# Two gate/up chunks computed by tokens and turned back, weight copies moved, dummies added

## The edit

Chunks 0 and 1 of gate/up are computed with the tokens as the stationary operand: for each token tile, twelve matmuls with 256 moving weight columns (gate, then up, of both chunks), the first tile's between the two halves of the layer norm. Their gated products come out with tokens on the partitions and are turned back by four transposes after chunk 3. Three dummies stand before each of the two tiles in place of ten. The parts of gate/up chunks 5, 6 and 7 move from ScalarE and VectorE in the last two passes to GpSimd, chunk 7 behind the first layer norm's inverse roots. In the pass NP - 3, b_high and b_low stand between the two heads' exponentials and reciprocals. At the front nine dummies stand before fold 0 and five between folds 0 and 1, where five stood before both. VectorE takes the second tile's moments before the first tile's low part.

```diff
-SPLIT_IN = [[], [0], [1], [2], [3], [4], [5, 6], [7]]
+SPLIT_IN = [[], [0], [1], [2], [3], [4], [], []]
+FIRST_POOL = 5
+BY_TOKENS = 2
...
+        def pair_of(parts, g, c):
+            return parts[:, 0, :].rearrange("p (j g c f) -> p g c j f", j=2, g=2, c=NC)[:, g, c, :, :]
...
             last.then_inc(ckv_done, 1)
+            keep_busy(9, t_ps[0])
+            fold_a(0)
             keep_busy(5, t_ps[0])
-            fold_a(0)
             fold_a(1)
...
-            for t in range(NT):
-                if t == 1:
-                    keep_busy(10, s_ps[0])
+            def turn(t):
                 pe.wait_ge(x1_ready, t + 1)
...
+            def gate_up_tokens(t):
+                pe.wait_ge(gu_lo_ready, BY_TOKENS)
+                pe.wait_ge(x1t_hi_ready, t + 1)
+                tok = slice(t * P, (t + 1) * P)
+                for g in range(2):
+                    ps = gu_ps[t][:, g * S:(g + 1) * S]
+                    for c in range(NC):
+                        nc.tensor.matmul(ps, x1t_hi[:, c, tok], pair_of(ff_hi, g, c), start=(c == 0), stop=False)
+                        nc.tensor.matmul(ps, x1t_hi[:, c, tok], pair_of(ff_lo, g, c), start=False, stop=False)
+                    if g == 0:
+                        pe.wait_ge(x1t_lo_ready, t + 1)
+                    for c in range(NC):
+                        last = nc.tensor.matmul(ps, x1t_lo[:, c, tok], pair_of(ff_hi, g, c), start=False,
+                                                stop=(c == NC - 1))
+                last.then_inc(gu_done, 1)
...
+            def turn_back():
+                pe.wait_ge(h_ready, BY_TOKENS)
+                for j in range(BY_TOKENS):
+                    for t in range(NT):
+                        last = nc.tensor.transpose(ht_ps[j][:, t * P:(t + 1) * P],
+                                                   h_sum[:, t, j * P:(j + 1) * P], ident[:, :])
+                last.then_inc(ht_done, 1)
+
+            turn(0)
+            keep_busy(3, s_ps[0])
+            gate_up_tokens(0)
+            turn(1)
+            keep_busy(3, t_ps[0])
+            gate_up_tokens(1)
+            gate_up(2)
+            gate_up(3)
+            turn_back()
+            for j in range(4, NJ):
+                gate_up(j)
...
                 if s + 2 < NP:
-                    for h in range(2):
-                        exps(s + 2, h)
+                    exps(s + 2, 0)
+                if s == NP - 3:
+                    b_high(s + 1)
+                if s + 2 < NP:
+                    exps(s + 2, 1)
...
-                if s + 1 < NP:
+                if s + 1 < NP and s != NP - 3:
                     b_high(s + 1)
...
+            moments_of(0, out_ps, out_done, 0)
+            scale_to(0, out_ps, 0, x1, x1_ready)
+            moments_of(0, out_ps, out_done, 1)
+            x1t_low(0)
+            scale_to(0, out_ps, 1, x1, x1_ready)
+            x1t_low(1)
...
+                if j == 3:
+                    for k in range(BY_TOKENS):
+                        ht_low(k)
...
+            def late_parts(j):
+                pool.wait_ge(ff_loaded[j // 2], 16)
+                keep(chunk_of(ff_hi, j), raw_of(j)).then_inc(late_hi_ready, 1)
+                pool.wait_ge(late_hi_ready, j - FIRST_POOL + 1)
+                low(chunk_of(ff_lo, j), raw_of(j), chunk_of(ff_hi, j)).then_inc(late_lo_ready, 1)
...
+            for j in range(FIRST_POOL, NJ - 1):
+                late_parts(j)
             inverse_roots(0)
+            late_parts(NJ - 1)
             for n in range(2 * ND):
                 down_parts(n)
```

More of the change, by code:

```diff
@@ L106, in layer @@
         act_g = sb("act_g", [P, 2, S])
-        h_sum = sb("h_sum", [P, 2, S])
+        h_sum = sb("h_sum", [P, BY_TOKENS + 2, S])
         h_hi, h_lo = o_hi, o_lo
@@ L124, in layer @@
         dn_ps = [o_bank, b_ps]
+        ht_ps = out_ps
         line_loaded, xt_loaded, wkva_loaded = (sem(f"{n}_loaded") for n in ("line", "xt", "wkva"))
@@ L149, in layer @@
             sem(n) for n in ("gu_hi_ready", "gu_lo_ready", "dn_hi_ready", "dn_lo_ready"))
+        late_hi_ready, late_lo_ready = sem("late_hi_ready"), sem("late_lo_ready")
+        ht_done, ht_hi_ready, ht_lo_ready = sem("ht_done"), sem("ht_hi_ready"), sem("ht_lo_ready")
         out_done, sum_ready, stats_ready, moments_ready, vareps_ready, rstd_ready, x1_ready, y_ready = (
@@ L183, in gu_of, with h_slot @@
             return parts[:, j // 2, at:at + P]
+        def pair_of(parts, g, c):
+            return parts[:, 0, :].rearrange("p (j g c f) -> p g c j f", j=2, g=2, c=NC)[:, g, c, :, :]
+        def h_slot(j):
+            return j if j < BY_TOKENS else BY_TOKENS + j % 2
         def chunk_of(parts, n):
@@ L212, in load_f @@
                 if i >= F_SLOTS:
-                    sp.wait_ge(gu_lo_ready, 2 * (i - F_SLOTS + 1))
+                    sp.wait_ge(gu_lo_ready, min(2 * (i - F_SLOTS + 1), FIRST_POOL))
+                if i == F_SLOTS + 2:
+                    sp.wait_ge(late_lo_ready, 1)
                 sp.dma_start(ff_raw[:, i % F_SLOTS, :], wff[i]).then_inc(ff_loaded[i], 16)
@@ L354, in down @@
                     pe.wait_ge(dn_lo_ready, j // 2 + 1)
-                    pe.wait_ge(h_lo_ready, j + 1)
+                    if j < BY_TOKENS:
+                        pe.wait_ge(ht_lo_ready, j + 1)
+                    else:
+                        pe.wait_ge(h_lo_ready, j - BY_TOKENS + 1)
                     cols = slice(t * P, (t + 1) * P)
@@ L419, in _, with gate_up @@
                 residual(dn_ps, x1, t)
-            pe.wait_ge(x1t_hi_ready, NT)
-            for j in range(NJ):
-                pe.wait_ge(gu_lo_ready, j + 1)
+            def gate_up_tokens(t):
[13 more added lines that the diff above has]
+                last.then_inc(gu_done, 1)
+            def gate_up(j):
+                if j < FIRST_POOL:
+                    pe.wait_ge(gu_lo_ready, j + 1)
+                else:
+                    pe.wait_ge(late_lo_ready, j - FIRST_POOL + 1)
                 if j >= len(gu_ps):
@@ L427, in _ @@
                     for c in range(NC):
[L428 to L434, removed]
-                last.then_inc(gu_done, 1)
+                        last = three(ps, gu_of(ff_hi, g, c, j), gu_of(ff_lo, g, c, j), x1t_hi[:, c, :], x1t_lo[:, c, :],
+                                     c == 0, c == NC - 1)
+                last.then_inc(gu_done, 1)
+            def turn_back():
[16 more added lines that the diff above has]
+                gate_up(j)
             down(0, range(NJ - 1))
@@ L535, in _ @@
                         .then_inc(tanh_ready, 1)
-                if j >= 1:
+                if j - 1 >= BY_TOKENS:
                     act.wait_ge(h_ready, j)
-                    copy(h_hi[:, j - 1, :], h_sum[:, (j - 1) % 2, :]).then_inc(h_hi_ready, 1)
+                    copy(h_hi[:, j - 1, :], h_sum[:, h_slot(j - 1), :]).then_inc(h_hi_ready, 1)
+                if j == 3:
+                    act.wait_ge(ht_done, 1)
+                    for k in range(BY_TOKENS):
+                        copy(h_hi[:, k, :], ht_ps[k][:, 0:S]).then_inc(ht_hi_ready, 1)
         @block.vector
@@ L585, in gate_up_low, with moments_of, scale_to @@
                 low(chunk_of(ff_lo, j), raw_of(j), chunk_of(ff_hi, j)).then_inc(gu_lo_ready, 1)
[L587 to L599, removed]
+            def moments_of(i, ps, done, t):
+                dve.wait_ge(done, t + 1)
+                nc.vector.bn_stats(stats[:, t, :], ps[t][:, 0:HID]).then_inc(stats_ready, 1)
+                dve.wait_ge(stats_ready, i * NT + t + 1)
+                nc.vector.bn_aggr(moments[:, t, :], stats[:, t, :]).then_inc(moments_ready, 1)
+                dve.wait_ge(moments_ready, i * NT + t + 1)
+                nc.vector.tensor_scalar(vareps[:, t:t + 1], moments[:, t, 1:2], LN_EPS, None, ALU.add)\
+                    .then_inc(vareps_ready, 1)
+            def scale_to(i, ps, t, to, ready):
+                dve.wait_ge(rstd_ready, i * NT + t + 1)
+                nc.vector.tensor_scalar(to[:, t, :], ps[t][:, 0:HID], moments[:, t, 0:1], rstd[:, t:t + 1],
+                                        ALU.subtract, ALU.mult).then_inc(ready, 1)
             nc.vector.memset(warm[:, :].bitcast(F32), 0.0).then_inc(warm_ready, 1)
@@ L670, in _ @@
                 if s + 2 < NP:
-                    for h in range(2):
-                        row_reciprocals(s + 2, h)
+                    row_reciprocals(s + 2, 0)
+                if s == NP - 3:
+                    b_low(s + 1)
+                if s + 2 < NP:
+                    row_reciprocals(s + 2, 1)
                 if s + 3 < NP:
@@ L676, in _, with x1t_low @@
                     fold_lo(s + 4)
-                if s + 1 < NP:
+                if s + 1 < NP and s != NP - 3:
                     b_low(s + 1)
             o_low(NP - 1)
-            norm(0, out_ps, out_done, x1, x1_ready)
-            for t in range(NT):
+            def x1t_low(t):
                 cols = slice(t * P, (t + 1) * P)
@@ L686, in _, with ht_low @@
```

(27 more changed lines are left out.)

## What the kernel has to compute

```python
# x: 8 x 256 tokens x 256, float32
ckv = x @ Wkva.T                                   # 64 latent + 64 rope
kv  = rms_norm(ckv[..., :64]) @ Wkvb.T             # 16 heads of 128 key + 128 value
attn = softmax(mask(q_full @ k_full.T * SCALE))    # 16 heads, rope on 64 of 192
x = layernorm(x + (attn @ v) @ Wo.T)
# feed-forward, hidden size 1024
gate, up = x @ w_gate.T, x @ w_up.T
x = layernorm(x + (silu(gate) * up) @ w_down.T)
```

## The kernel as it stood

| | |
|---|---|
| two runs | 87.57 and 89.9 us (median 88.73) |
| profiled execution | 87.52 us, its span 85.7 us |
| spans of the eight cores | 84.6 to 85.7 us |
| TensorE (PE) busy | 78.6 us, 92% |
| VectorE (DVE) | 53.3 us, 62% |
| ScalarE (ACT) | 44.4 us, 52% |
| GpSimd (POOL) | 33.8 us, 39% |

### One profiled run, no edit

One profiled execution on the slowest core, in us unless ns is written; L12 is line 12 of the kernel. 1 busy time (PEld: TensorE's weight loads), 2 busy tenths in 40 slices (PEclk: granted clock), 3 DMA queues, 4 the chain that ended last, 5 costly groups with the idle time before them and its releaser, 6 DMA issues.

```text
span 85.7 us, 1841 instructions; the slowest of 8 cores (84.6 to 85.7 us)
## 1 busy us (share of the span) xinstructions
PE 78.6 (92%) x632; PEld 71.9 (84%) x632; DVE 53.3 (62%) x190; ACT 44.4 (52%) x147; POOL 33.8 (39%) x70
## 2 busy tenths in 40 slices
PE   4999799999999999999999987999989999999900
PEld 4999699998978979799797854889959999999900
DVE  2443534754829759678596869654551798984550
ACT  4123264568497968959688698510111355541000
POOL 5002993072967290751506143002099980000220
PEclk9999999999999999999999999999999999999999
DMA  1979999999938613067130700330000000000011
GB/s 17 210 219 303 308 307 309 312 248 329 295 156 149 257 31 125 0 175 222 21 140 0 245 0 0 103 149 0 0 0 0 0 0 0 0 11 0 0 61 61
DMA packets 3755, 10.21 MB, mean 119 GB/s; under 512 B 417, under 2 KB 802, under 8 KB 3746
## 3 DMA queue, kind: packets, MB, share of 16 engines
q1 hardware_dynamic: 3744, 10.09, 40.2%
q10 hardware_dynamic: 2, 0.00, 0.0%
HBM read 9.83 MB, written 0.26 MB: 118 GB/s over the span
## 4 chain that ended last, share of the span: by engine, by line
PE 61%; ACT 11%; DVE 9%; DMA 8%; issue 4%; SPq 2%; POOL 1%; POOLq 1%
ACT prob L460 9%; DMA wa_raw<-wa_dram 8%; PE t_ps L298 5%; PE o_ps L313 4%; PE a_ps L262 4%; PE q_ps L248 4%; PE q_ps L246 4%; PE q_ps L247 4%; PE b_ps L323 3%; DVE prob L562 3%; PE s_ps L287 3%; PE s_ps L428 3%; PE t_ps L428 2%; PE t_ps L433 2%; PE s_ps L433 2%
## 5 line engine op out<-in xcount | busy, mean ns | idle before, releaser
L723 POOL TENSOR_SCALAR prob<-prob,rrow 128x128 f32<-128x128 f32 (+1 forms) x32 | 13.1, 425 | 20.8 <-DVE rrow L569 20.6
L460 ACT ACTIVATE prob<-prob,nmax 128x128 f32<-128x128 f32 (+1 forms) x32 | 14.2, 444 | 5.4 <-DVE nmax L562 5.4
L736 POOL TENSOR_TENSOR rstd<-vareps,mhalf 128x1 f32<-128x1 f32 x4 | 2.2, 550 | 20.6 <-DVE vareps L595 20.6
L562 DVE CUSTOM_DVE_ANT_0 prob<-s_ps,mask 128x128 f32<-128x128 f32 (+1 forms) x32 | 9.6, 354 | 0.2
L246 PE MATMUL q_ps<-xt_hi,a_hi 128*128 128x256 f32 x28 | 8.0, 287 | 0.0
L248 PE MATMUL q_ps<-xt_hi,a_lo 128*128 128x256 f32 x28 | 7.9, 283 | 0.0
L247 PE MATMUL q_ps<-xt_lo,a_hi 128*128 128x256 f32 x28 | 7.9, 282 | 0.0
L262 PE MATMUL a_ps<-wa_raw 128*128 128x64 f32 x56 | 7.1, 270 | 0.0
L298 PE MATMUL t_ps<-ident,prob 128*128 128x128 f32 x48 | 7.0, 282 | 0.0
L262 PEld LDWEIGHTS a_ps<-wa_raw 128*128 128x128 f32 x56 | 6.9, 192 | 0.1
L287 PE MATMUL s_ps<-kt,q 128*128 128x128 f32 x32 | 6.4, 281 | 0.1
(11 more groups left out here) (150 smaller groups left out, 239.9 us busy)
## 6 DMA issues: line engine op xcount, KB each, us to landing
wa_raw<-wa_dram SPq DMA_DIRECT2D x8, 448.0 KB, 7.4
ff_raw<-wff_dram SPq DMA_DIRECT2D x6, 512.0 KB, 4.9
wb_raw<-wb_dram SPq DMA_DIRECT2D x8, 320.0 KB, 4.5
xt<-xt_dram SPq DMA_DIRECT2D x1, 256.0 KB, 3.1
out_dram<-y SPq DMA_DIRECT2D x2, 128.0 KB, 1.7
wkvat<-wkva_dram SPq DMA_DIRECT2D x1, 128.0 KB, 2.2
line<-line_dram ACTq DMA_DIRECT2D x1, 0.8 KB
```

Source lines behind the costliest of these rows:

```text
L460: last = nc.scalar.activation(prob[:, i, h, cols], prob[:, i, h, cols], ACT.Exp, bias=nmax[:, i, h, t:t + 1], scale=-1.0, accum_out=rowsum ...
L562: last = nc.vector.tensor_tensor_reduce(out=prob[:, i, h, cols], in0=s_ps[h][:, cols], in1=mask[:, (1 - t) * P:2 * P], scale=-SCALE, scala ...
L723: last = nc.gpsimd.tensor_scalar(prob[:, i, h, cols], prob[:, i, h, cols], rrow[:, i, h, t:t + 1], 1.0, ALU.mult, ALU.mult)
```

## Forecast, written ahead of the run

The prediction took nearly the whole kernel to be bound by TensorE. Its terms, 0.5 - 0.8 - 0.4 = -0.7 us from the profiled 87.5, gave 86.8 us, range 85.7 to 88.3.

## On the chip

The kernel now needs 1.2% less time.

| | before | after |
|---|---|---|
| median | 87.65 us (10 runs) | 86.54 us (12 runs) |
| profiled execution | 87.52 us | 86.56 us |
| its span | 85.7 us | 84.8 us |
| spans of the eight cores | 84.6 to 85.7 us | 83.5 to 84.8 us |

The ratio is 0.9875, with a 95% interval of 0.9852 to 0.9897: the changed kernel is about 1.1 us faster. The ratios leave out executions over 1.5% above the fastest of the same kernel or with one die held back by its clock, such as one of the changed kernel at 96.1 us with four cores at 0.82 to 0.95; the medians count them.

A forecast was written before the change was run, and what follows sets the result against it.

The forecast's parts named there:

- three places on TensorE's path: Front +0.5 us, the seventh pair's wait for value weights -0.8, layer norm's gap -0.4 after VectorE's lateness.
- The wait for the value weights' low part: Seventh pair: the last value weights' fold waits 0.8 us for the preceding low part; the earlier copy removes it, -0.8 us.
- The front: Before folds 0 and 1: the added dummies start fold 1 near 9.9 instead of 9.38, delaying what follows, +0.5 us.
- The layer norm's gap: Between 61.10 and 64.12: twelve gate/up matmuls replace dummies, -1.44; late end +0.2, turning back +0.55; -0.7 us for TensorE.
- +0.2 was forecast: In layer norm's gap: token tile 0's matmuls end a little after the second tile's normalised rows are ready, +0.2 us, estimated.
- 0.55 was forecast: Turning back the gate/up products: four transposes at 0.81/6 us each, +0.55 us.
- VectorE too late for the last down chunk: Tail: VectorE's low parts, slowed by GpSimd's longer work, eat 0.3 us of TensorE's 0.7 gain, leaving -0.4.
- picked between none and 1.5: Last down chunk: from all of the tail's 0.7 us gain arriving to low parts piling up, 1.5 us late.

## Afterwards

### Why the prediction was right, and where its terms were off

The forecast was 0.7 us faster, 86.8 us, from three places on TensorE's path; measured were 1.1 us and 86.54 us (ratio 0.9875, interval 0.9852 to 0.9897). **The main cause is the earlier copy of the seventh pair's value weights: it alone shortened attention, from the start of the first pair's softmax to the statistics of the second token tile in the first layer norm, from 45.88 to 45.01 us.** The chunks by tokens, with nothing else changed, gave almost as much in the tail, the stage from there to the first statistics of the second layer norm (0.84 us); the move of gate/up parts to GpSimd took 0.29 of that back, so that 0.57 us is left. The front dummies cost 0.28 us.

- *The wait for the value weights' low part, forecast -0.8.* Right. The kernel before waited 0.83 us for it; with only the copies moved, that wait was gone and attention was 0.87 us shorter, on every core. It came whole because the second half of the exponentials, now one copy later, still ended at 51.64 us, 1.7 us before the transposes of that pair. Taking gate/up parts off ScalarE and VectorE in the same passes added nothing: with them put back attention was as short (45.00 to 45.03 us).
- *The front, forecast +0.5.* The direction was right, the size was not: the front dummies alone cost 0.28 us (ratio 1.0032, interval 1.0008 to 1.0056). The forecast moved fold 1, the second product of query weights at the front, from 9.38 to about 9.9 and added the whole difference. In the chain that ended last the fold that follows dummies lasts 0.84 us and not 1.10, since TensorE no longer stands still ahead of it; so fold 1, although it started 0.55 us later in the chain (9.93), ended only 0.29 later. Nor is the cost the same in every execution, as the old front hangs on the loads: softmax began on the latest core at 15.22, 15.72 and 15.89 us in three profiled kernels with the old front and no fallen clock, and at 15.50 to 15.59 in three with the new one.
- *The layer norm's gap, forecast -0.7 for TensorE.* Measured -0.86, from the statistics of the second token tile to the end of gate/up: 14.80 us (61.10 to 75.90) before, 13.94 (60.51 to 74.45) after. Twelve matmuls gone to the gap are -1.44. Against them the second tile's chunks start 3.45 us after the statistics and not 3.02, +0.43 where +0.2 was forecast: the first tile's matmuls push the transposes 0.34 us back, and three dummies add the rest. The turning back takes 0.44 where 0.55 was forecast. What the forecast did not have: gate/up used to begin behind a pause, and its 96 matmuls took 11.78 us instead of 96 times 0.12 = 11.52; now three dummies lead into it, -0.26. That adds up to -0.83; the last 0.03 is that the matmuls take a little under 0.12.
- *VectorE too late for the last down chunk, forecast +0.3.* Right in size and cause, 0.29 us, though 0.3 was picked between none and 1.5, so the close hit is in part luck. TensorE was through with the rest at 77.28, just as the last chunk's low part (77.20) came, and the matmul after that break took 0.36 us in the chain instead of 0.12. With the gate/up parts 5 to 7 back on ScalarE and VectorE, GpSimd ended 2 us earlier in the tail, the break was gone and the tail took 17.17 us instead of 17.46. Of VectorE's queue one low part differs: it took 0.41 us instead of 0.89, and all behind it came earlier. The Trainium skill, "GPSIMD Engine Reference", section "1. Specifications", says that GpSimd's way to SBUF is shared with VectorE and that VectorE's instructions with two SBUF inputs contend with it. The trace agrees: while GpSimd subtracted, a low part made from two SBUF tiles took 1.04 and 0.89 us, one made from a PSUM bank and an SBUF tile 0.41 us, and one from two SBUF tiles takes 0.43 with GpSimd still.

The sum of the measured terms, 0.28 - 0.87 - 0.86 + 0.29 = -1.16 us, is what the two traces show, within 0.01, between the starts of the last output tile (83.09 and 81.94). The output then took 0.2 us longer in the profiled execution, which leaves the 0.96 us between the two profiled executions. The forecast's net was short of that sum by 0.46 us, and the two restarts of TensorE that it did not see, 0.26 us each, are the largest part; the late start of the second tile's chunks took 0.23 of it back.

One effect was not forecast: what the front dummies are worth when loads come late. On one chip a core's mean clock fell under 0.982 in 20 of 43 executions of kernels with the old front (the kernel before and three variants), and in none of 6 with the dummies. In a later batch on that chip, one of seven executions of the kernel before had such a core. With the five old dummies removed as well, all five executions had such a core and the median was 1.3 us above that of the kernel before (89.4 and 88.06 us). That longer pauses of TensorE at the front make these falls more frequent is shown by that. That fourteen dummies prevent them rests on 6 executions there and on 12 of 13 of the changed kernel, whose lowest core clock was 0.986, and is likely rather than shown; four cores of the thirteenth had 0.82 to 0.95. On another chip, where the kernel before showed no falls in 17 executions, the dummies were a plain cost of 0.28 us.

### What to carry to other kernels

When TensorE is busy nine tenths of the time, look for the waits of half a microsecond or more and ask which in-order engine held the result back: one copy moved ahead of work that had slack paid 0.87 us, as much as a reshaped stage did (0.84). Look whether a removed wait takes a restart with it: that was 0.26 us at the front and at the start of gate/up, but next to nothing in the seventh pair, where a wait of 0.83 us gave back 0.87. And price what a filler delays by the end of the next work, not by its start. Work moved to another engine should be priced by what it slows where it now runs: here, on GpSimd, it stretched one low part of VectorE from 0.41 to 0.89 us, relieved nobody on the path and cost 0.29 us.

### What the runs showed of the hardware

- The same eight fold matmuls took 1.10 us behind a pause of TensorE and 0.84 us behind dummies (in the chain that ended last). There the first gate/up matmul behind a pause took 0.38 us and the following ones 0.12.
- Without any dummies at the front, three of eight cores ran at half the clock for over 3 us each, beginning between 9.5 and 10.5 us. The slowest had paused for 0.76 and 0.74 us between 6 and 10 us. The cores that fell had two waits of 0.4 to 0.9 us each; others with pauses as long (1.1 and 0.7, or 1.3 us) did not fall. In the changed kernel with the old front one core waited 1.5 and 0.6 us and kept its clock. The Trainium skill, "TensorE: Matmul & The Clock Gate", section "HAM oscillation — how this bites in real kernels", tells of waits of some microseconds for a transfer, between stretches of matmuls, that let the clock fall. The trace agrees that the clock fell behind waits for transfers, but here they were under 1 us each. What decides between cores with like waits stays open.
- In the kernel with only the chunks by tokens such a fall held the start of one core's softmax back to 16.81 us, against at most 15.41 on the other cores of that execution.
- Four transposes of 128x128 float32, back to back, took 0.44 us.
